# Graph attention of eight heads: rows split inside the rounds, two pairs of blocks with one mask, weighting on VectorE

## The diff under test

The two calls of the stage become one, with eight heads in four groups of two. `R` has room for two groups. Only the first group's rows are split ahead of the rounds; the rows of each later group are split in pieces of four tiles inside the four rounds of the group before (`next_tiles`). The low part goes to `R` straight from VectorE's subtraction, without a cast on ScalarE. Pairs 0 and 4 of each round get no `under` mask: TensorE multiplies the adjacency itself with the rows and `above` with the negated rows (`less`), three products for a block where there were two. The weighting and the adding of the branches move from GpSimd to VectorE. The products with zeros go: the first product of an accumulator opens it, and one product of a single column closes the round. Of removed blocks only the first lines are shown.

```diff
-def heads_attend_halves(pr, c, fac, seq_dram, arow_dram, hid_dram, H, DH, g, HG, keep=None):
+def heads_attend_halves(pr, c, fac, seq_dram, arow_dram, hid_dram, H, DH):
     nc = pr.nc
     adjT = c["adjT"]
     W = DH + 1
+    HG = 2
...
+    NB = 4
+    PAIRS = NT // 2
+    LEAD = 2
+    LATE = 2
+    ROUNDS = H * HALVES
+    ONE = (0, 4)
+    ONE_TILES = [2 * jp + v for jp in ONE for v in range(2)]
+    MASKS = 2 * PAIRS - len(ONE)
+    upto = [2 * (jp + 1) - sum(o <= jp for o in ONE) for jp in range(PAIRS)]
...
+        R = pr.sb("R", [P, 2 * HG, NT, 2, PARTS, W], BF16)
+        less = pr.sb("less", [P, 2 * HG, len(ONE_TILES), PARTS, W], BF16)
...
+        def next_tiles(r):
+            g, part = r // (HG * HALVES) + 1, r % (HG * HALVES)
+            return [[(g, 4 * part + v) for v in pair] for pair in ((0, 1), (2, 3))] if g < GROUPS else [[], []]
...
+            def cast(g, j, p):
+                b, n = j % 4, 4 * g + j // 4
+                act.wait_ge(rest_done[b], 4 * n + 2 + p)
+                if g >= 2:
+                    act.wait_ge(mask_used, PAIRS * HALVES * HG * (g - 1))
+                nc.scalar.copy(R[:, HG * (g % 2):HG * (g % 2 + 1), j, :, p], rest[b][:]).then_inc(cast_done[b], 1)
+            def negative(g, j):
+                act.wait_ge(rest_done[j % 4], 4 * (4 * g + j // 4) + 4)
+                heads = slice(HG * (g % 2), HG * (g % 2 + 1))
+                nc.scalar.activation(less[:, heads, ONE_TILES.index(j)].rearrange("p h q w -> p h (q w)"),
+                                     R[:, heads, j, 1].rearrange("p h q w -> p h (q w)"), ACT.Copy, scale=-1.0).then_inc(less_done, 1)
+            def raws(r, jp):
                 h, half = r // HALVES, r % HALVES
-                act.wait_ge(a_loaded[h % 2], 16 * (h // 2) + 16)
-                for jp in pairs:
...
+                n = PAIRS * r + jp
+                if n >= NB:
+                    act.wait_ge(mask_used, n - NB + 1)
+                for v in range(2):
+                    nc.scalar.activation(above[jp % NB][:, v, :], arow[h % 2][:, half * NH:(half + 1) * NH], ACT.Relu,
+                                         bias=fac[:, 5, 2 * jp + v, h:h + 1], scale=STEEP).then_inc(raw_done, 1)
+            for four in range(NT // 4):
+                for p in range(2):
+                    for b in range(4):
+                        cast(0, 4 * four + b, p)
+            act.wait_ge(a_loaded[0], 16)
+            for jp in range(2):
+                raws(0, jp)
+            for j in ONE_TILES:
+                negative(0, j)
             for r in range(ROUNDS):
-                raws(r, range(PAIRS))
+                act.wait_ge(a_loaded[r // HALVES % 2], 16 * (r // HALVES // 2) + 16)
+                first, second = next_tiles(r)
+                casts = {4: [(t, 0) for t in first], 5: [(t, 1) for t in first] + [(t, 0) for t in second], 6: [(t, 1) for t in second]}
+                for jp in range(PAIRS):
+                    if r or jp >= 2:
+                        raws(r, jp)
+                    for (g, t), p in casts.get(jp, ()):
+                        cast(g, t, p)
+                for g, t in first + second:
+                    if t in ONE_TILES:
+                        negative(g, t)
...
+            def weigh(g, j):
+                b, n = j % 4, 4 * g + j // 4
+                dve.wait_ge(seq_loaded[b], 16 * n + 16)
+                if n:
+                    dve.wait_ge(rest_done[b], 4 * n)
+                factor = fac[:, 0:2, j, g * HG:(g + 1) * HG].rearrange("p v h -> p h v").unsqueeze(3)
+                nc.vector.tensor_tensor(rest[b][:, :, :, 0:DH], seq[b][:].unsqueeze(2).broadcast_to([P, HG, 2, DH]),
+                                        factor.broadcast_to([P, HG, 2, DH]), ALU.mult).then_inc(rest_done[b], 1)
+                nc.vector.tensor_copy(rest[b][:, :, :, DH:W], factor).then_inc(rest_done[b], 1)
+            def part(g, j, p):
+                return R[:, HG * (g % 2):HG * (g % 2 + 1), j, :, p]
+            def take_high(g, j):
+                b, n = j % 4, 4 * g + j // 4
+                dve.wait_ge(cast_done[b], 2 * n + 1)
+                nc.vector.tensor_tensor(rest[b][:], rest[b][:], part(g, j, 0), ALU.subtract).then_inc(rest_done[b], 1)
+            def take_middle(g, j):
+                b, n = j % 4, 4 * g + j // 4
+                dve.wait_ge(cast_done[b], 2 * n + 2)
+                nc.vector.tensor_tensor(part(g, j, 2), rest[b][:], part(g, j, 1), ALU.subtract).then_inc(rest_done[b], 1)
+            def masks(r, jp):
+                m, half = jp % NB, r % HALVES
+                edge = adjT[:, 2 * jp:2 * jp + 2, half * NH:(half + 1) * NH]
+                dve.wait_ge(raw_done, 2 * (PAIRS * r + jp) + 2)
+                nc.vector.tensor_tensor(above[m][:], above[m][:], edge, ALU.min).then_inc(mask_done, 1)
+                if jp not in ONE:
+                    dve.wait_ge(mask_done, MASKS * r + upto[jp] - 1)
                     nc.vector.tensor_tensor(under[m][:], edge, above[m][:], ALU.subtract).then_inc(mask_done, 1)
-            def out(r):
-                u = r % 2
...
             def end(r):
-                dve.wait_ge(mix_done, r + 1)
+                h, u, t0 = r // HALVES, r % 2, r % HALVES * TH
+                link = Link(dve, order, 3 * r)
                 for k in range(TH):
                     dve.wait_ge(sums_done, TH * r + k + 1)
-                    nc.vector.tensor_reduce(S[r % 2][:, k], acc[k][:].rearrange("p v q w -> p v w q"), AX.X, ALU.add) \
-                        .then_inc(sums_read, 1)
+                    nc.vector.tensor_reduce(S[:, k], acc[k][:].rearrange("p v q w -> p v w q"), AX.X, ALU.add).then_inc(sums_read, 1)
+                dve.wait_ge(sums_read, TH * (r + 2))
+                factor = fac[:, 2:4, t0:t0 + TH, h:h + 1].rearrange("p v t h -> p t v h")
+                link(nc.vector.tensor_tensor(both[:], S[:], factor.broadcast_to([P, TH, 2, W]), ALU.mult))
                 if r:
-                    out(r - 1)
+                    dve.wait_ge(out_done, r)
+                link(nc.vector.tensor_tensor(q[:], both[:, :, 0, :], both[:, :, 1, :], ALU.add))
+                link(nc.vector.reciprocal(q[:, :, DH:W], q[:, :, DH:W]))
+                if r >= 2:
+                    dve.wait_ge(hid_stored[u], 16 * (r // 2))
+                nc.vector.tensor_tensor(y[u][:], q[:, :, 0:DH], q[:, :, DH:W].broadcast_to([P, TH, DH]), ALU.mult).then_inc(out_done, 1)
             dve.sem_inc(sums_read, TH)
-            in_rounds(masks, end)
-            out(ROUNDS - 1)
...
+            for four in range(NT // 4):
+                for step in (weigh, take_high, take_middle):
+                    for b in range(4):
+                        step(0, 4 * four + b)
             for r in range(ROUNDS):
-                h, u, t0 = r // HALVES, r % 2, r % HALVES * TH
-                link = Link(pool, order_mix, r)
...
+                first, second = next_tiles(r)
+                steps = {3: [(weigh, t) for t in first], 4: [(take_high, t) for t in first] + [(weigh, t) for t in second],
+                         5: [(take_middle, t) for t in first] + [(take_high, t) for t in second], 6: [(take_middle, t) for t in second]}
+                for jp in range(PAIRS):
+                    masks(r, jp)
+                    if jp == LEAD - 1 and r:
+                        end(r - 1)
+                    for step, (g, t) in steps.get(jp, ()):
+                        step(g, t)
+            end(ROUNDS - 1)
-            pe.sem_inc(mask_used, NB)
-
...
+            def products(slot, half, j, k):
+                m, v = j // 2 % NB, j % 2
+                sides = [(above[m][:, v, cols(k, P)], 0, R[:, slot, j, 0])]
+                if j // 2 in ONE:
+                    sides.append((above[m][:, v, cols(k, P)], 1, less[:, slot, ONE_TILES.index(j)]))
+                    sides.insert(0, (adjT[:, j, cols(half * TH + k, P)], 1, R[:, slot, j, 1]))
+                else:
+                    sides.append((under[m][:, v, cols(k, P)], 1, R[:, slot, j, 1]))
+                for n, (mask, side, rows) in enumerate(sides):
+                    ins = nc.tensor.matmul(acc[k][:, side].rearrange("p q w -> p (q w)"), mask, rows.rearrange("p h q w -> p (h q w)"),
+                                           start=(j == 0 and n == 0), stop=(j == NT - 1 and n == len(sides) - 1),
+                                           skip_group_check=True)
                 return ins
-            def zeros(k, start):
-                return nc.tensor.matmul(acc[k][:].rearrange("p v q w -> p (v q w)"), c["zero16"][:, 0:P],
...
+            def round_of(i, u, hh, half):
+                r = HALVES * (2 * HG * i + HG * u + hh) + half
+                slot = bass.ds(HG * u + hh, 1)
+                for jp in range(PAIRS - LATE):
+                    for v in range(2):
+                        j = 2 * jp + v
+                        pe.wait_ge(rest_done[j % 4], 32 * i + (16 * u + 4 * (j // 4) + 4))
+                    if jp in ONE:
```

(128 more changed lines are left out.)

10 lines of the change are left out of this document (removed).

## What the kernel has to compute

```python
Wh = jnp.einsum('nf,hfd->hnd', x, W)                     # 8 heads, 64 wide
e_src = jnp.einsum('hnd,hd->hn', Wh, a1)
e_dst = jnp.einsum('hnd,hd->hn', Wh, a2)
e = jax.nn.leaky_relu(e_src[:, :, None] + e_dst[:, None, :], ALPHA)
e = jnp.where(adj[None] > 0, e, NEG)
att = jax.nn.softmax(e, axis=-1)
h = jnp.einsum('hnm,hmd->hnd', att, Wh)
h = jax.nn.elu(h)
```

## Baseline

| | before |
|---|---|
| time, median of 3 (lowest to highest) | 3755.41 us (3753.49 to 3756.61) |
| profiled execution, time | 3756.53 us |
| profiled execution, span | 3754.8 us |
| granted TensorE clock, mean | 0.935 |
| TensorE matmul busy | 3211.6 us (86%) |
| VectorE busy | 2446.1 us (65%) |
| ScalarE busy | 1488.7 us (40%) |
| GpSimd busy | 498.6 us (13%) |

### One profiled run, no edit

One profiled execution on the slowest core, in us unless ns is written; L12 is line 12 of the kernel. 1 busy time (PEld: TensorE's weight loads), 2 busy tenths in 40 slices (PEclk: granted clock), 3 DMA queues, 4 the chain that ended last, 5 costly groups with the idle time before them and its releaser, 6 DMA issues. The chain is left out here.

```text
span 3754.8 us, 69880 instructions
## 1 busy us (share of the span) xinstructions
PE 3211.6 (86%) x27728; PEld 2186.6 (58%) x27728; DVE 2446.1 (65%) x3456; ACT 1488.7 (40%) x2024; POOL 498.6 (13%) x602
## 2 busy tenths in 40 slices
PE   8789988979967999978689976729949979899999
PEld 5579868964446444437455743419838847544444
DVE  7439937964459877319999992849979933233333
ACT  4439737855532343232232211256656633111111
POOL 0010000001225011006212220301101100000000
PEclk9899999989988999999899988869979989999999
DMA  7134101123244000024323210820010041111210
GB/s 275 41 112 146 31 25 51 53 93 128 103 155 139 17 17 23 17 73 138 138 76 104 96 56 17 319 68 18 23 51 20 20 143 62 70 51 66 71 59 31
DMA packets 164198, 299.87 MB, mean 80 GB/s; under 512 B 65864, under 2 KB 91336, under 8 KB 156744
## 3 DMA queue, kind: packets, MB, share of 16 engines
q1 hardware_dynamic: 137296, 210.08, 17.1%
q0 software_dynamic: 26768, 88.10, 6.0%
HBM read 200.42 MB, written 96.67 MB: 79 GB/s over the span
## 5 line engine op out<-in xcount | busy, mean ns | idle before, releaser
L1528 PE MATMUL o<-Xa,WT 128*128 128x512 f32 x1024 | 445.8, 593 | 0.0
L700 PE MATMUL acc<-R,M 128*128 x12288 | 397.5, 194 | 19.5 <-DVE M L650 16.3
L700 PEld LDWEIGHTS acc<-R,M 128*128 128x128 bf16 x12288 | 387.8, 98 | 32.7 <-issue 28.0
L1685 DVE SCALAR_TENSOR_TENSOR below<-E,th 128x2048 bf16<-128x2048 f32 x160 | 386.3, 2470 | 1.4
L912 PE MATMUL acc<-R,above 128*128 x2048 | 365.3, 249 | 25.4 <-DVE under L868 25.0
L1552 PE MATMUL zps<-XW,edges 128*128 128x256 bf16 x3072 | 344.3, 276 | 48.0 <-issue 19.3
L716 ACT ACTIVATE M<-arow,fac 128x2048 bf16<-128x2048 f32 x192 | 365.5, 2000 | 9.6 <-DMA arow<-arow_dram 9.6
L912 PE MATMUL acc<-R,under 128*128 x2048 | 364.5, 249 | 0.0
L1552 PEld LDWEIGHTS zps<-XW,edges 128*128 128x128 bf16 x3072 | 302.8, 99 | 92.6 <-issue 48.8
L1528 PEld LDWEIGHTS o<-Xa,WT 128*128 128x128 f32 x1024 | 193.5, 191 | 240.0 <-issue 240.0
L852 ACT ACTIVATE above<-arow,fac 128x1024 bf16<-128x1024 f32 x256 | 278.0, 1140 | 137.7 <-PE acc L912 127.8
(11 more groups left out here) (346 smaller groups left out, 4911.0 us busy)
## 6 DMA issues: line engine op xcount, KB each, us to landing
edges<-tiles_dram SPq DMA_DIRECT2D x64, 512.0 KB, 3.7
arow<-arow_dram SPq DMA_DIRECT2D x24, 1024.0 KB, 4.8
raw<-in_adj SPq DMA_DIRECT2D x16, 1024.0 KB, 6.6
a<-in_adj SPq DMA_DIRECT2D x16, 1024.0 KB, 6.6
XW<-parts SPq DMA_DIRECT2D x16, 768.0 KB, 8.0
x<-in_x SPq DMA_DIRECT2D x32, 256.0 KB, 5.9
seq_dram<-seq POOLq DMA_DIRECT2D x32, 256.0 KB, 4.3
seq<-seq_dram SPq DMA_DIRECT2D x64, 128.0 KB, 2.2
```

The lines of the kernel that those rows point to most:

```text
L700: ins = nc.tensor.matmul(acc[t // per][:, t % per].rearrange("p v w -> p (v w)"), M[m][:, t * P:(t + 1) * P], R[:, bass.ds(j, 1), p, cols( ...
L1528: ins = nc.tensor.matmul(o[:], WT[u % 2][:, j, :], Xa[:, j, :], start=(j == 0), stop=(j == NT - 1))
L1685: ins = nc.vector.scalar_tensor_tensor(out=junk[u], in0=Ev[:, u, :], scalar=th[:, u:u + 1], in1=Ev[:, u, :], op0=ALU.is_ge, op1=ALU.mult, ...
```

## A guess before measuring

The prediction took VectorE to bound the rounds. Its terms, -54 for the gap, -22 for the first split and +19 for sixteen rounds, gave -57 us, of which it took 55: 3700 us, range 3680 to 3725.

## Timing with the edit

Change in run time: -1.1%.

| | before | changed |
|---|---|---|
| time, median of 4 (lowest to highest) | 3754.45 us (3753.45 to 3756.61) | 3713.73 us (3711.03 to 3715.12) |
| ratio, 95% interval | | 0.989 (0.9873 to 0.9907) |
| profiled execution, time and span | 3756.53, 3754.8 us | 3711.03, 3709.0 us |
| granted TensorE clock, mean | 0.935 | 0.943 |
| VectorE busy | 2446.1 us | 2408.0 us |

The kernel is 40.7 us faster by the medians. The two profiled executions are 45.8 us apart, as the one of before is the slowest of its four and the one of after the fastest, so a ledger made from the two traces has 5 us that the medians don't.

What follows compares the result with a forecast made beforehand.

Steps and rivals of the forecast that it cites:

- The gap: Between the two calls, last mask to first mask: some 59 us pass, about 5 of reductions stay, so 54 us go.
- The first split: Ahead of the rounds: it covers two heads in place of four, about 23 us for 45, another 22 us saved.
- VectorE's rounds with a piece of the split: Twelve rounds that also split four tiles of two heads: about 28.7 us each on VectorE, now 26.6.
- The forecast's own terms: VectorE's round: masks 17.1 us, reductions 3.9, division 1.0, weighting and adding branches about 1.8, splitting four tiles about 4.6.
- The base: VectorE's round before the change, taken as 26.6 us: 21.7 masks, 3.9 reductions, 1.0 division.
- the growth of sixteen rounds: All rounds of the stage, twelve with a split and four without: about 19 us longer together.
- The last four rounds: Rounds without a split: about 24.5 to 25 us each, where TensorE is as long as VectorE.
- Its slack absorbs them: TensorE in the rounds: 289 products at 0.09 us take at most 26 us, under VectorE's 28.7.
- The strongest way to the other side: Split inside rounds makes three engines wait in turn through four mask buffers: 7 us a round, about 3790 us; slower, chance 0.03.

## Afterwards

### Why the prediction was right in direction and too high in size

The forecast was 3700 us with 3680 to 3725; 3713.73 us was measured. The gain was forecast as 55 us and is 40.7 us.

The main cause of the gain is the time between and ahead of the rounds. The kernel before stopped TensorE for a whole split of the rows twice, and the change splits two of eight heads ahead and the rest inside rounds that go on: the 86.5 us between the reductions of the last round of one call and of the first of the next are gone, and 22.6 us of the first split. The split moved alone, with all else as before, gained 16.4 us (3738.4 for 3754.7). The rest alone, one mask for two of eight pairs, the branches on VectorE and no zeros, lost 13.8 us (3768.5). Together they gain 40.7 us, 38 more than the sum of the two. Most of this depends on which engine bounds: with a piece of the split in a round VectorE does, and what is taken from it counts (31.8 us a round with the split alone, 28.8 with the whole change, 33 us in the eleven rounds between first reductions); without, TensorE's products and its waits for VectorE make up the round, and rounds keep their 26.4 us. The other part is that two calls pay for the later first reductions twice, by 6.0 and 5.5 us, and one call once, by 3.0.

- **The gap, forecast 54 us.** Measured 56.6: 86.5 us between the reductions of the last round of one call and the first of the next, and 22.8 for the period before it, less two periods of 26.33. Right within 3 us. The prediction took 59 us from the last mask to the next first one; the trace has 61.9, and less the 5 us of reductions that stay this is 56.9.
- **The first split, forecast 22 us.** From its first operation to the first mask 44.8 us before, 22.2 after. Right. But the first round behind it, from first mask to first reductions, grew from 26.1 to 29.1 us, which was not in the sum.
- **VectorE's rounds with a piece of the split, forecast 28.7 us.** Measured 28.8 in the mean of eleven periods (from the first reductions of one round to those of the next), one of them 32.9 us long through a stall of TensorE, and 28.4 without that one. The forecast's own terms, 17.1 + 3.9 + 1.0 + 1.8 + 4.6, add up to 28.4 and not to 28.7, so the stall fell into a margin that had no source: that is luck. The masks took 17.1 us as forecast and the branches 1.9 for 1.8 (by the 0.7 to 0.8 us for 512 elements that the 1.8 was said to come from, it should have been 2.1 or more). A tile was split in 0.41 + 0.34 + 0.34 us, start to start, 4.4 us for four where 4.6 were forecast. With both masks put back for every pair these rounds took 30.5 us and the kernel 3727.3, so VectorE bounds here, as the prediction had it. The base was too high, 26.6 us added up from durations where the periods are 26.33; that alone makes the growth of sixteen rounds 4 us larger.
- **The last four rounds, forecast 24.5 to 25 us. This step failed.** Of TensorE's 32 added products the prediction said "Its slack absorbs them". The rounds take 26.4 us, no less than the 26.33 before, TensorE busy for 52.03 of 53 us and VectorE for 46.60. The slack was judged at 26 us of TensorE under VectorE's 28.7, and then carried to rounds in which VectorE has only 23.2 us of work. There TensorE has none: its 289 products, 0.086 us apart, are an estimated 24.9 us by themselves, and 1.6 us of waits come on top, most of them for accumulators that VectorE has not read yet. The forecast had the products and left out the waits. With the third product left out, 32 fewer, these rounds took 25.1 us, so the 32 products cost 1.3 us a round. With the rest of the change and the old splits the rounds took the same 26.4 us, VectorE idle for 20 of 179 us. That VectorE's reductions come late because of the four mask buffers is what the waits suggest; no run with more buffers tested it. This step and the base together are worth about 10 us.
- **The start of the program, not in the sum.** GpSimd's first `affine_select` came at 8.85 us instead of 2.03, and the stage began 4.8 us later. Of the eight kernels measured, the five without the branches on GpSimd had it at 8.7 to 8.9 us, the three with them at 2.0. With 32 memsets on GpSimd in their place it stayed at 8.71. The 4.8 us are not exact: among the three with an early start the stage began at 2475.6, 2472.5 and 2471.6 us.
- **The strongest way to the other side, not seen.** The prediction feared that the split in the rounds would make three engines wait in turn, 7 us a round. These rounds have such waits, but small ones, 7.7 us of VectorE's time from 2595 to 2855 us.

The ledger in the two profiled executions: forecast -57; gap -2.6, first split and its load -1.2, first round +3.0, the sixteen rounds +9.4 (they grew by 28.4 us where 19 were forecast; by the terms of the forecast, 28.7 and 24.5 to 25 for 26.6, it is 17 to 19), start +4.8, end of the last round -2.6, later stages +0.4. That makes -45.8 us, as far as the spans are apart. The 5 us between this and the medians is scatter of the executions, which no run resolves.

### What to carry to other kernels

An operation taken from an engine is worth its time only in stages where that engine bounds: here leaving out the second masks of two pairs was worth 13.5 us with the split in the rounds, and the bundle it came with cost 13.8 us without it. So price a bundle of changes together, with the bound that each stage will have afterwards. When one engine's share of a round shrinks, don't take the next longest busy time as the new round: add the waits that it has for the others. Here the round took 26.4 us, where VectorE's work came to 23.2 and TensorE's products to 24.9.

### What the runs showed of the hardware

GpSimd and VectorE stop one another, and in this stretch the times agree to the hundredth. VectorE's timeline of the kernel before:

```profile
2638.45 2.97 DVE L866 TENSOR_TENSOR above<-above,adjT 128x2048 bf16<-128x2048 bf16 x1
2641.46 2.02 DVE L868 TENSOR_TENSOR under<-adjT,above 128x2048 bf16<-128x2048 bf16 x1
```

GpSimd's timeline of the kernel before, in the same stretch:

```profile
2637.84 2.50 POOL L900 TENSOR_TENSOR both<-S,fac 128x1040 f32<-128x1040 f32 x1 [23.03 <-DVE S L883]
2640.42 1.98 POOL L903 TENSOR_TENSOR q<-both 128x520 f32<-128x520 f32 x1
```

The min ends 1.08 us after GpSimd's first operation (2641.42 and 2640.34), the subtraction 1.08 us after its second (2643.48 and 2642.40), and alone a mask takes 1.22: each mask seems to do nothing until GpSimd is through. In the same way GpSimd's second operation ends 0.98 us after the min; it took 1.98 us here and 1.12 at the end of a call, where VectorE had stopped. The Trainium skill, "SBUF — State Buffer", section "SBUF: two separate sides", calls the port pair that the two share an exclusive lock and not a bandwidth split, held for the whole instruction; the trace of the kernel before agrees.

The late `affine_select` was not expected: 7.0 us of "issue" at the start of the program, with nothing in the trace beside it. In eight kernels it went with two operations that stand 2500 us later: absent with them, there without. The Trainium skill, "GPSIMD Engine Reference", section "Instruction dispatch", gives about 6 us for the first call of a freshly loaded GpSimd kernel, with no instruction visible in the profile. The size is near, but no run here shows that it is this.

TensorE had a stall of the same name in the middle of the changed stage, between its eighth and ninth rounds, where its outer loop turns. Its timeline:

```profile
2746.18 0.26 PE L946 MATMUL acc<-R,adjT 128*128 x1 [3.52 <-issue]
```

That round took 32.9 us between reductions where its neighbours took 28.0. All six kernels with one call have this stall at the same place, 2.6 to 3.5 us long. The kernel before, whose loop turns at every second round, has one of 1.1 to 1.2 us at each such turn, ahead of its weight loads. What it is was not tested.

A TensorE that idled longer got a slower clock. In the rounds with a split it idled once a round for 2.1 to 2.7 us in the changed kernel, with 288 products a round, and the granted clock of the stretch was 0.97. With the third product left out and with both masks it idled for 3.8 to 3.9 us, and the clock was 0.92 and 0.91. The length of the idle time isn't all of it: with the branches on GpSimd it was 2.6 to 2.7 us and the clock 0.95. Behind such an idle time products began 0.16 us apart, at the level of 1.2 GHz, where they otherwise begin 0.08 to 0.09 apart, at 2.4. So part of what products taken away from TensorE save goes to slower ones. VectorE bounds these rounds, so no run shows what this costs in the kernel's time.
